# A transformer block in float32: output projection and cross-attention mixing with the model dimension in the partitions and the tokens streaming

**Profiler page.** How to read it: one execution, slowest core, us unless ns; L and a number is a source line. 1 busy time by engine, 2 the same in 40 slices (tenths; PEclk the granted TensorE clock), 3 DMA queues, 4 the chain that set the end, 5 groups by cost and what they waited for, 6 DMA issues and landing times.

```text
span 319.1 us, 6474 instructions
## 1 busy us (share of the span) xinstructions
PE 309.4 (97%) x2132; PEld 276.7 (87%) x2132; DVE 221.5 (69%) x719; ACT 214.4 (67%) x683; POOL 163.7 (51%) x164
## 2 busy tenths in 40 slices
PE   8999999999999999999999999999999999999992
PEld 7687879999999999999999989999898999999881
DVE  3788667777688787666667858778574876841673
ACT  3567887888687867667666656667764666694362
POOL 1675755586867767684554334454243654210223
PEclk9999999999999999999999999999999999999998
DMA  7442222242522211120001101111001100000001
GB/s 256 163 135 65 73 62 66 68 137 70 198 68 66 68 67 36 35 61 21 21 32 34 35 33 35 34 35 34 2 33 35 35 2 34 2 0 0 2 34 66
DMA packets 9808, 17.95 MB, mean 56 GB/s; under 512 B 1200, under 2 KB 2480, under 8 KB 9648
## 3 DMA queue, kind: packets, MB, share of 16 engines
q1 hardware_dynamic: 9632, 17.28, 17.3%
q10 hardware_dynamic: 144, 0.26, 0.2%
HBM read 16.49 MB, written 1.05 MB: 55 GB/s over the span
## 4 chain that ended last, share of the span: by engine, by line
PE 89%; DVE 5%; ACT 2%; DMA 1%; issue 1%; POOL 1%; SPq 0%; POOLq 0%; ACTq 0%; DVEq 0%
PE bank_v L280 15%; PE bank_y L280 14%; PE bank_q L280 14%; PE bank_k L280 12%; PE bank_o L375 6%; PE bank_s L352 5%; PE bank_s L346 4%; PE bank_o L377 4%; PE bank_t L364 2%; PE bank_t L363 2%; DMA rope<-x_T_dram 1%; PE bank_o L412 1%; PE bank_o L442 1%; DVE rope L635 1%; DVE rope L636 1%
## 5 line engine op out<-in xcount | busy, mean ns | idle before, releaser
L1109 POOL TENSOR_TENSOR qk_lo<-stage,qk_hi 128x512 fp32r<-128x512 f32 x32 | 41.0, 1280 | 111.5 <-ACT qk_hi L866 111.5
L902 ACT ACTIVATE probs<-masked,nmin 128x128 f32<-128x128 f32 x128 | 49.9, 391 | 51.7 <-DVE nmin L651 45.4
L634 DVE TENSOR_TENSOR rope<-bank_q,cosT 128x512 f32<-128x512 f32 x32 | 22.1, 692 | 45.2 <-PE bank_q L280 44.2
L1125 POOL TENSOR_TENSOR kr<-rope 128x512 f32<-128x512 f32 x32 | 41.6, 1299 | 5.1 <-DVE rope L636 5.0
L1125 POOL TENSOR_TENSOR qr<-rope 128x512 f32<-128x512 f32 x32 | 41.2, 1289 | 5.5 <-DVE rope L636 5.5
L912 ACT ACTIVATE probs<-probs,rinv 128x128 f32<-128x128 f32 x128 | 41.0, 390 | 0.8
L280 PE MATMUL bank_v<-v_hi,x_hi 128*128 128x256 f32 x128 | 39.3, 307 | 0.0
L280 PE MATMUL bank_y<-o_hi,head_hi 128*128 128x256 f32 x128 | 36.7, 287 | 0.0
L280 PE MATMUL bank_v<-v_hi,x_lo 128*128 128x256 f32 x128 | 36.3, 284 | 0.0
L280 PE MATMUL bank_y<-o_hi,head_lo 128*128 128x256 f32 x128 | 36.3, 283 | 0.0
L280 PE MATMUL bank_y<-o_lo,head_hi 128*128 128x256 f32 x128 | 36.2, 283 | 0.0
(11 more groups left out here) (196 smaller groups left out, 885.4 us busy)
## 6 DMA issues: line engine op xcount, KB each, us to landing
stage<-w_qk_dram SPq DMA_DIRECT2D x31, 256.0 KB, 2.9
stage<-w_v_dram SPq DMA_DIRECT2D x8, 256.0 KB, 2.9
stage<-w_o_dram SPq DMA_DIRECT2D x8, 256.0 KB, 2.9
acc<-x_nat_dram SPq DMA_DIRECT2D x1, 1024.0 KB, 5.0
rope<-x_T_dram SPq DMA_DIRECT2D x2, 256.0 KB, 4.0
acc<-ctx_T_dram SPq DMA_DIRECT2D x1, 512.0 KB, 5.1
acc<-x_T_dram SPq DMA_DIRECT2D x1, 512.0 KB, 5.0
out_dram<-acc SPq DMA_DIRECT2D x2, 256.0 KB, 2.5
```

The costliest lines, as they stand in the source:

```text
L634: dve.tensor_tensor(both(rope[:, n, :]), both(src[:, :]), table(cosT[:, :]), ALU.mult)
L902: last = act.activation(probs[:, u % 2, b, o], masked[:, b, o], ACT.Exp, bias=nmin[:, b, c:c + 1], scale=-1.0, accum_out=rsum[:, 2 * b + c ...
L1109: pool.tensor_tensor(qk_part(qk_lo, u), staged(u % 2), qk_part(qk_hi, u).bitcast(F32), ALU.subtract).then_inc(lo_done[u % 2], 1)
L1125: pool.tensor_tensor(dst[:, u % 2, :], rope[:, n, :], rope[:, n + 1, :], ALU.add).then_inc(rotated, 1)
```

**Timings so far.**

| | before |
|---|---|
| median of 3 runs | 321.19 us (321.17 to 321.35) |
| the profiled execution's own time | 321.26 us |
| its span | 319.1 us |
| PE busy | 309.4 us (97%) |
| PEld busy | 276.7 us |
| DVE busy | 221.5 us |
| ACT busy | 214.4 us |
| POOL busy | 163.7 us |

**Reference program.**

```python
x = layernorm(x + attention(x))        # 16 heads of 128, rope, causal window of 64 keys, y = heads @ w_o.T
x = layernorm(x + x @ softmax(q k.T))  # q, k from ctx (4 x 256 x 128); the softmax is 256 x 256 per batch
x = layernorm(x + ffn(x))              # x @ W.T + 16 * lora; 8 gates by softmax, the top 2 weight rank-16 parts
```

**Modification.**

- The output projection takes the weights `o_hi` and `o_lo` as the stationary operand and streams the heads' 512 tokens: six matmuls of 512 columns in a unit, in place of twelve of 256. Its result has the model dimension in the partitions.
- x is loaded once more in that layout (in place of `x_nat`), and the attention is added there (`sum_T`). The mixing matmul reads the sum directly, with `mix_T` stationary, and gives x2 in the layout that the gates and the dense layer want.
- Four copies and the two sets of transposes that fed them become two copies and two sets of transposes (`rows_of_sum`, `rows_of_mixed`) that only feed the norms' statistics, which DVE reads from PSUM.
- The steps of `between` are placed anew, and the tail works in pairs of tiles (B2, B3) in another order: the mixing's first half runs on the first half of the model; the low-rank part of B1 moves from ahead of the last output projections into the tail; on DVE the second norm's statistics of all four tiles now come before the first gates, and `ln3_sums(B1)` stands between the two gates.

```diff
-        B0, B1 = (0, 2), (2, 2)
+        sum_T = acc[:, :, :].rearrange("p a n -> p (a n)").rearrange("p (k t) -> p k t", k=KT)
+
+
+        B0, B1, B2, B3 = ((i, 2) for i in range(0, TILES, 2))
         T4, T5, T6, T7 = ((i, 1) for i in range(4, TILES))
-        T45, T67 = (4, 2), (6, 2)
...
-        def x1_T(part):
-            i, n = part
-            return energy[:, i // 2 % 2, :, i % 2 * P:(i % 2 + n) * P]
+        def tokens_of(part):
+            return slice(part[0] * P, end(part) * P)
...
         def rows(part):
-            return acc[:, part[0]:end(part), :]
+            home = (energy if part[0] < 4 else mix_T)[:, 0:2, :, :].rearrange("p b m n -> p (b m) n")
+            return home[:, part[0] % 4:part[0] % 4 + part[1], :]
...
-        bank_mix = {0: bank_o, 2: bank_o}
-        bank_a = {0: bank_o, 2: bank_o, 4: bank_q, 5: bank_t, 6: bank_o, 7: bank_s}
-        bank_l = bank_a | {2: bank_v}
-        bank_b = {0: bank_o, 2: bank_q, 4: bank_y[0], 5: bank_v, 6: bank_y[1], 7: bank_k}
+        bank_mix = {0: bank_o, 2: bank_o, 4: bank_s, 6: bank_k}
+        bank_g = {0: bank_o, 2: bank_o, 4: bank_s, 6: bank_k}
+        bank_l = bank_g | {2: bank_v}
+        bank_r = {0: bank_o, 2: bank_o, 4: bank_o, 6: bank_y[0]}
+        bank_z = {0: bank_o, 2: bank_o, 4: bank_v, 6: bank_t}
+        bank_f = [bank_o, bank_o, bank_q, bank_q, bank_y[1], bank_v, bank_o, bank_y[0]]
+
+        def fed_rows(part):
+            i, n = part
+            c = i % 2 * DM if i < 4 else 0
+            return bank_f[i][:, c:c + n * DM]
...
             def out_project(u):
 
-                g, b, pair = group(u), u % 2, u // 2 % 2
+
+                g, d, pair = group(u), u % 2, u // 2 % 2
                 if loads_vo(u):
                     pe.wait_ge(lo_done[WO], g + 1)
                 pe.wait_ge(head_done, 2 * (u // 2) + 2)
-                if u == b and b < 2:
+                if u == d:
                     pe.wait_ge(xproj_copied, 2)
-                if u == HALF + b:
-                    pe.wait_ge(x1_summed, 2 * b + 2)
-                for m in range(2):
-                    c = b * SEQ + m * P
-                    for j in range(2):
-                        slot = 2 * pair + j
-                        rhs = [o_part(w, g)[:, j * DM:(j + 1) * DM] for w in (o_hi, o_lo)]
-                        mm = three_passes(bank_y[b][:, m * DM:(m + 1) * DM],
-                                          (head_hi[:, slot, c:c + P], head_lo[:, slot, c:c + P]), rhs,
-                                          g == 0 and m == 0 and j == 0, g == GROUPS - 1 and m == 1 and j == 1,
-                                          skip_group_check=True)
+                if u == HALF + d:
+                    pe.wait_ge(x1_summed, d + 1)
+                for j in range(2):
+                    slot, c = 2 * pair + j, j * DM + d * P
+                    mm = three_passes(bank_y[d][:, :], [o_part(w, g)[:, c:c + P] for w in (o_hi, o_lo)],
+                                      (head_hi[:, slot, :], head_lo[:, slot, :]),
+                                      g == 0 and j == 0, g == GROUPS - 1 and j == 1, skip_group_check=True)
                 mm.then_inc(y_ready, 1)
...
-            def transpose_part(part, dst):
-                i, n = part
-                for k in range(KT):
-                    for m in range(n):
-                        c = (k * n + m) * P
-                        mm = pe.transpose(dst[:, c:c + P], acc[:, i + m, k * P:(k + 1) * P], ident)
+            def row_transposes(part, src, dst):
+                for m in range(part[1]):
+                    for k in range(KT):
+                        c = (m * KT + k) * P
+                        mm = pe.transpose(dst[:, c:c + P], src[:, k, m * P:(m + 1) * P], ident)
                 return mm
 
-            def x1_transposes(part):
-                pe.wait_ge(x1_summed, end(part))
-                transpose_part(part, bank_a[part[0]]).then_inc(x1T_ready, part[1])
+            def summed(part):
+
+                return {0: 2, 2: 2, 4: 4, 6: 5}[part[0]]
+
+            def rows_of_sum(part):
+                pe.wait_ge(x1_summed, summed(part))
+                row_transposes(part, sum_T[:, :, tokens_of(part)], bank_r[part[0]]).then_inc(first_rows, 2)
+
+            def rows_of_mixed(part):
+                pe.wait_ge(x2T_copied, end(part))
+                row_transposes(part, x2_T(part), bank_z[part[0]]).then_inc(second_rows, 2)
+
+            def mix_half(part, k):
+
+                i = part[0]
+                for c in range(KT):
+                    mm = pe.matmul(bank_mix[i][:, c * SEQ:(c + 1) * SEQ], mix_T[:, i // 2, k, c * P:(c + 1) * P],
+                                   sum_T[:, k, tokens_of(part)], start=(k == 0 and c == 0),
+                                   stop=(k == KT - 1 and c == KT - 1), skip_group_check=True)
+                return mm
 
             def cross_mix(part):
-                i, n = part
-                pe.wait_ge(x1T_copied, end(part))
-                pe.wait_ge(mix_centred, i // 2 + 1)
-                for m in range(n):
-                    for k in range(KT):
-                        mm = pe.matmul(bank_mix.get(i, bank_b[i])[:, m * DM:(m + 1) * DM], x1_T(part)[:, k, m * P:(m + 1) * P],
-                                       mix_T[:, i // 2, k, :], start=(k == 0), stop=(k == KT - 1))
-                mm.then_inc(xm_ready, n)
-
-            def x2_transposes(part):
-                pe.wait_ge(x2_summed, end(part))
-                transpose_part(part, bank_a[part[0]]).then_inc(x2T_ready, part[1])
+                pe.wait_ge(mix_centred, part[0] // 2 + 1)
+                pe.wait_ge(x1_summed, summed(part))
+                mix_half(part, 0)
+                mix_half(part, 1).then_inc(xm_ready, 2)
...
+            def low_ranks(part):
                 pe.wait_ge(lT_copied, end(part))
                 for m in range(part[1]):
-                    dense(part, m)
-                    mm = low_rank(part, m)
-                mm.then_inc(f_ready, part[1])
-
-            def last_low_rank(part):
-                pe.wait_ge(lT_copied, end(part))
-                low_rank(part, 0).then_inc(f_ready, 1)
...
-            pe.wait_ge(v_copied, UNITS)
-            lora_transposes(B1)
             out_project(UNITS - 3)
             attend(UNITS - 1)
             pe.wait_ge(q_scaled, UNITS)
-            feed_forward(B1)
+            dense(B1, 0)
+            dense(B1, 1)
             out_project(UNITS - 2)
             out_project(UNITS - 1)
 
-            pe.wait_ge(x3_summed, end(B1))
-            x1_transposes(T4)
-            x1_transposes(T5)
+            pe.wait_ge(mix_centred, BATCH)
+            pe.wait_ge(masked_done, 2 * UNITS)
+            pe.wait_ge(x1_summed, 3)
+            mix_half(B2, 0)
+            pe.wait_ge(k_scaled, UNITS)
+            mix_half(B3, 0)
             pe.wait_ge(head_done, UNITS)
-            x1_transposes(T6)
-            cross_mix(T4)
-            pe.wait_ge(masked_done, 2 * UNITS)
-            x1_transposes(T7)
+            rows_of_sum(B2)
+            mix_half(B2, 1).then_inc(xm_ready, 2)
+            rows_of_sum(B3)
+            mix_half(B3, 1).then_inc(xm_ready, 2)
             pe.wait_ge(v_copied, UNITS)
-            cross_mix(T5)
-            cross_mix(T6)
-            x2_transposes(T4)
-            x2_transposes(T5)
-            pe.wait_ge(k_scaled, UNITS)
-            cross_mix(T7)
-            gates(T4)
-            gates(T5)
-            x2_transposes(T6)
-            x2_transposes(T7)
-            dense(T4, 0)
-            gates(T6)
-            gates(T7)
-            dense(T5, 0)
-            dense(T6, 0)
-            lora_transposes(T4)
-            lora_transposes(T5)
-            dense(T7, 0)
-            last_low_rank(T4)
-            last_low_rank(T5)
-            lora_transposes(T6)
-            lora_transposes(T7)
-            last_low_rank(T6)
-            last_low_rank(T7)
+            lora_transposes(B1)
+            gates(B2)
+            low_ranks(B1)
+            rows_of_mixed(B2)
+            gates(B3)
+            pe.wait_ge(t_copied, UNITS)
+            rows_of_mixed(B3)
+            dense(B2, 0)
+            pe.wait_ge(ln_moments[1], end(B2))
+            dense(B2, 1)
+            pe.wait_ge(ln_moments[0], end(B3))
+            dense(B3, 0)
+            lora_transposes(B2)
+            dense(B3, 1)
+            low_ranks(B2)
+            lora_transposes(B3)
+            low_ranks(B3)
...
-            def flat(part):
-                return rows(part).rearrange("p m n -> p (m n)")
-
-            def add_attention(part):
-
-                i, n = part
-                b, m = i // 2 % 2, i % 2
-                dve.wait_ge(y_ready, UNITS // 2 * (i // 4) + HALF - 1 + b)
-                if part == B0:
+            def add_attention(half, d, cols):
+
+                dve.wait_ge(y_ready, HALF * half + HALF - 1 + d)
+                if half == 0 and d == 0:
                     dve.wait_ge(nat_in, 16)
```

(296 more changed lines are left out.)

**After the run.** Run time stayed within half a per cent, up by 0.42%.

The changed kernel takes 322.45 us (322.33 to 322.86, 6 runs) against 321.19 us before (321.06 to 321.35, 6 runs); the ratio is 1.0042, with a 95% interval of 1.0031 to 1.0053. It is 1.3 us slower, where 1 us faster was forecast.

A forecast was written before the change was run, and what follows sets the result against it. TensorE, busy for 97% of the span, was taken to bound the kernel until the last output projection. A gain of 3.8 us less a tail 2.7 us longer made it some 1 us faster: 320.2 us, range 318.2 to 322.2.

The forecast's parts named there:

- a gain of 3.8 us up to the last projection's end: Up to the last output projection: it should end about 3.8 us earlier than its 297.5.
- a tail 2.7 us longer: After the last output projection: later gates and statistics between the two gates add 2.4 to 2.8 us, taken as 2.7.
- the 2.8 us for the wider matmuls: In the units: an output projection falls from 1.45 to 1.36 us, so 32 units give back about 2.8 us.
- the length of the old tail: After the last projection, before the change: gates begin 8.0 us after it, the last statistics end at 16.3 us.
- The low-rank part moved into the tail: Ahead of the last projection: two low-rank matmuls of tiles 2 and 3 and their transposes leave, another 1.1 us.
- What stands between the gates: In the tail on VectorE: the third norm's statistics of tiles 2 and 3, about 0.9 us, stand between the two gates.
- The way to a slower time that was named: Attend waits 0.3 us in each of four units, tail grows 4 us: 322.4 us; slower by over 0.2% had 0.25.

**Why the prediction was wrong.**

**The main cause.** The kernel became slower because in its tail, after the last output projection, the gates on VectorE, which lie on the path to the end, start later and further apart. The matmuls alone would have made it faster. With the transposes that feed the second norm's statistics moved ahead of the gates' logits and of a low-rank part in TensorE's order, ScalarE's copies following it, and no work left out, the kernel took 320.44 us instead of 322.45: these 2.0 us are more than the whole loss of 1.3 us. The new layout puts a transpose between the mixed sum and its statistics, where VectorE used to read the rows that ScalarE had copied. For tiles 4 and 5 that transpose stood behind 2.2 us of matmuls whose results VectorE could use only later (0.22 us of transposes, 0.93 of logits, 1.00 of low-rank matmuls on the chain). The order of the statistics and gates on VectorE itself wasn't new: before, too, all four tiles' statistics came ahead of the first gates.

**Which steps failed.** The forecast set a gain of 3.8 us up to the last projection's end against a tail 2.7 us longer. Two of its terms failed: the 2.8 us for the wider matmuls, which are worth 1.4 us, and the length of the old tail, which it counted from a wrong mark and so put 1.3 us too long. The first leaves 2.4 against 2.7, the second 3.8 against 4.0; either one alone brings the forecast to about nothing, and together they make it 1.6 us slower.

**The output projection: direction right, size off by half.** The forecast took 2.8 us from 32 units, 1.45 us for twelve narrow matmuls against six steps of 0.226 us (its own numbers give 2.9 to 3.0). Cut back to 256 columns, the changed kernel took 323.87 us, 1.4 us more, so that is what the width is worth. The block of twelve takes 1.44 us in the units (12 steps of 0.120), and the wide ones go in steps of 0.232 us, not in the 0.226 that the k projection showed; six take 1.40 us. A gain of 0.09 us a unit that hangs on the difference of two numbers near 1.4 can't bear an error of 3% in one of them. The Trainium skill, TensorE: Matmul & The Clock Gate, section Back-to-back issue gap, gives the isolated distance of warm matmuls as N/2.4 + 2.5 ns. By it, an estimate, the gain would be about 0.015 us in a unit. The trace doesn't agree with its constant: 0.120 and 0.232 us are 13 and 19 ns above the columns at 2.4 GHz (107 and 213 ns). For a stream of weight loads and matmuls, which this kernel's are, the same section of the Trainium skill gives about 131 ns at 512 columns, and the trace doesn't show that either.

**The low-rank part moved into the tail: right.** The last projection was to come 3.8 us earlier in all. Its last matmul came 2.5 us earlier, from 298.61 to 296.07: 1.4 us of the width and the 1.1 us of the moved low-rank part and its transposes. These 1.1 us are no gain of their own, as the forecast saw: the part lies again on the chain ahead of the gates, with 1.2 us.

**The tail: the mark was misread.** The forecast took 297.5 us as the end of the last output projection. That is the end of the last but one, which released VectorE's first add; the last projection's last matmul starts at 298.61. Before, VectorE began its tail while TensorE was still projecting. From the right mark the old tail takes 6.8 us to the gates, not 8.0, and 15.0 to the last statistics, not 16.3. The new times were close for their own mark: 9.5 us to the gates was forecast, and 305.74 stands 9.4 us behind the projection's end at 296.3; to the end of the last statistics 18.7 to 19.1 was implied, and 19.6 came. So the forecast growth of 2.7 us was 4.7 us. The wrong mark is 1.3 of the difference, and most of the rest is half a microsecond that the last statistics came later because the clock was at half under the last low-rank matmuls of the profiled execution.

**What stands between the gates: right.** The third norm's statistics of tiles 2 and 3 were put at 0.9 us. With them in VectorE's idle time and the low-rank part ahead of the mixing, the gates started 0.94 us closer to each other, and the kernel took 321.46 us, 1.0 less.

**What the forecast left out.** Of the 4.7 us, 2.8 come before the first gates, 0.9 between the two and 1.0 behind the second. About half of this last 1.0 is the half clock. The other half most likely comes with the work in pairs. Before, TensorE transposed the gates' output tile by tile, and from VectorE's last `lora` to the statistics that it leads to it was 1.8 us (310.73 to 312.56). Now TensorE waits for both tiles, and at full clock, in the kernel with the statistics' transposes moved ahead, it was 2.4 us (309.78 to 312.15). No run tests this by itself.

**The sum.** In place of 3.8 less 2.7 stand 2.5 less 4.7 to the last statistics, 2.2 us slower; behind them the rest of the span is 0.4 us shorter (319.1 - 313.56 = 5.5, 320.9 - 315.73 = 5.2). That gives the 1.8 us between the two spans. Without the half microsecond of the fallen clock 1.3 us are left, and the medians are 1.3 apart.

**The way to a slower time that was named: half of it happened.** It had two parts. The attention matmul was to wait in units 21 to 28, 1.2 us in all, until VectorE had read its statistics out of bank_o; the view of waits after lists no such wait. The tail was to grow by 4 us, and it grew by 4.7. That the 322.4 us stated for it lie so near the measured 322.45 is partly luck: its own terms add up to 322.6, one of them didn't happen, and the width that it kept at 2.8 us gave 1.4.

**The clock isn't the cause.** The profiled execution had half the clock under the last low-rank matmuls (granted clock 0.50 of full, 1.2 GHz). With 15 extra matmuls in TensorE's waits the clock stayed at full speed there in the profile, and the median was 322.50 us against 322.45.

**What to carry to other kernels.**

Where a stage after the last big matmul block is a chain over several engines, write down for each engine what the next gate waits for, and let TensorE make that first; here the order alone was worth 2.0 us, more than all that the wider matmuls gave. Take the start of a tail from the last instruction of the block on its own engine, not from the first one that it releases elsewhere: a consumer that starts on the first half hides the difference. And when a gain is a small difference of two block times, read both from the middle of the kernel, and don't take the step of one projection for that of another.

**What the hardware showed that wasn't expected.**

- Matmuls of 512 columns followed each other in 0.226 us in the k projection (five steps in 1.13 us) and in 0.232 us in the output projection (five steps in 1.16 us), with another block ahead of them and other operands. What makes the 6 ns wasn't tested.
- The granted clock fell to half at 313.8 us in the changed kernel's profile, after waits of 1.4 and 1.6 us with 2.2 us of work between them, and the last two low-rank matmuls took 1.8 us from the first start to the last end, where they took 1.1 at full clock. With the statistics' transposes moved ahead, TensorE waited once for 1.2 us and once for 0.5, and the clock fell at about 313 us, 0.5 us after its last matmul. With the low-rank part moved out of the middle the waits were 1.4, 0.7 and 0.5 us, and the clock still stood at 1.00 until 317, more than 2 us after the last matmul. With one profile of each, what decides the moment isn't shown.
